# Expert gate and up as seven block products (Strassen-Winograd) of two batches, in two passes, with a narrow exact router

## The chip, the cores and the metric

The kernel is one program on one core of a Trainium2 chip. It owns a TensorE (matrix products, PE in the profile), a VectorE (DVE), a ScalarE (ACT), a GpSimd (POOL), a sync engine that issues the transfers (SP), 16 DMA engines, an SBUF and a PSUM of eight banks of 128 x 512 f32. The engines run their own instruction lists in order and meet by semaphores. The metric is the device time of one execution in microseconds (us); lower is better.

## What is computed

Four blocks in a row on x of 4 batches x 512 tokens x 512 features, each followed by x = layernorm(x + block(x)): a pooling attention, a dense gated layer (2048 wide), an attention over lags 0 to 3 with 16 heads of 128, and a layer of experts. The change is in the last:

```python
# x: (4, 512, 512); Wg, Wu: (8, 512, 512); Wd: (8, 512, 512); Wr: (512, 8)
weights = _golden_weights(x, Wr, temperature)      # from sigmoid(x @ Wr / temperature), per token and expert
gate = jnp.einsum('btd,edf->betf', x, Wg)
up   = jnp.einsum('btd,edf->betf', x, Wu)
h = jax.nn.silu(gate) * up
e_out = jnp.einsum('betf,efd->betd', h, Wd)
out = jnp.einsum('bte,betd->btd', weights, e_out)
```

All eight experts work on all tokens; the weights of tokens only scale what is added.

## The kernel before

**Products.** Each f32 operand is split into a high part (rounded to fp32r, by ScalarE's copy) and a low part (what is left, by a subtraction on GpSimd or VectorE). `product` (lines 44 to 46) adds high x high, high x low and low x high: three TensorE instructions, each of a stationary block of 128 x 128 and a moving one of 128 x 512, for each block of 128 of the contraction.

**Experts, class `Gated` (from line 635).** The 8 x 512 expert features are 16 units of 256. For a unit u and a batch t, `gate_up` computes gate and up of the two chunks of 128 features (f = 0, 1): four contraction blocks, three instructions each, into banks A and S0 (gate) and B and S1 (up). `silu` (ScalarE, line 761) takes gate from its bank, `chunk` (VectorE, line 791) multiplies it with up, `inner_hi` (ScalarE, 767) and `inner_lo` (GpSimd, 771) split the result. `down` multiplies it with the unit's down weights: four tiles of 128 tokens, six instructions each, into T, O, OP0, OP1; `add` (VectorE, 806) adds each tile to x in SBUF, scaled by the token's weight for the expert. TensorE's order is gate_up(u, t+1), down(u, t), and so on, so that each has a whole batch of time. Weights of a unit are loaded once (three transfers of 512 KB into one of two buffers), split once (1024 columns an operation: lines 684 and 689) and used for four batches.

**Rows.** `Turn` (line 424) transposes x by TensorE, batch by batch; `high` (ScalarE) and `low` (VectorE) make `xT_hi` and `xT_lo` straight from the bank.

**Router, class `Projection`.** Its 8 columns are padded to 128: per batch 12 instructions of 512 columns give 128 x 512 logits (`product_row`), ScalarE copies them, and four narrow f32 products with the identity (`turn_row`, line 866) turn them back to tokens. `Route` then computes the weights: a chain of some 30 small VectorE steps with sigmoid and exponentials on ScalarE, each with a table load (lines 909 to 914, 928 to 963).

**Around the change.** The order of all engines is written out by hand. The last steps of the lag stage overlap the start of the experts: out_projection of the last head, the scaling, residual and normalisation of each batch (`scale_rows`, `with_residual`, `statistics`, `normalise`), its turn, its router part. At the end `norm3` normalises and stores the batches, the last one tile by tile (`close`).

**Lag stage, for the rows.** Line 2197 is a VectorE product of two SBUF tensors (lag_cross), line 1947 a GpSimd sum (lag_square). They belong to no part that is changed.

Of the kernel before, what the change touches and what calls it, by code (L numbers as in the profile page):

```python
# [15 lines left out]
P = 128  # L16
# [15 lines left out]
def f32(ap):  # L32

    return ap.bitcast(F32)
# [778 lines left out]

class Projection:
# [64 lines left out]

class Route:  # L880
# [26 lines left out]
    def scalar(self, act):  # L907
        act.wait_ge(self.s_t, 1)
        act.activation(self.inh, self.out, ACT.Sigmoid, scale=self.inv_t).then_inc(self.s_inh, 1)
        act.wait_ge(self.s_dist, 1)  # L910
# [8 lines left out]

    def vector(self, dve):  # L920
# [3 lines left out]
        CENTER, LOWER, UPPER, E = self.CENTER, self.LOWER, self.UPPER, EXPERTS  # L924
        over = lambda t: t.unsqueeze(2).to_broadcast([P, NTT, E])
        step = Chain(dve, self.s_own).link
        dve.wait_ge(self.s_inh, 1)
        dve.tensor_scalar(dist, inh, CENTER, None, ALU.subtract).then_inc(self.s_dist, 1)
# [45 lines left out]
def layers(nc, mem, a, lag_b, saved, store):  # L974
# [13 lines left out]
    EUNITS = EXPERTS * EXPERT_WIDTH // UNIT  # L988
    WIDTH = KC * UNIT
    dense_w = (a["dense_gate"], a["dense_up"], a["dense_down"])  # L990
    expert_w = (a["expert_gate"], a["expert_up"], a["expert_down"])
    with phase(nc) as ctx:
# [4 lines left out]
        def overlay(prefix, entries):  # L997
# [3 lines left out]
            with ExitStack() as room:  # L1001
                for n, (what, words, dt) in enumerate(entries):
                    t = room.enter_context(nc.sbuf_tensor(f"{prefix}_{what or n}", [P, words], dt))
                    if what:
# [6 lines left out]
                                 for part in ("hi", "lo")])  # L1011
        for g in range(BATCH):
# [16 lines left out]
        with ExitStack() as room:  # L1029
# [8 lines left out]
                              for what, dt in (("raw", F32), ("w_hi", F32R), ("w_lo", F32R)) for m in range(3)]  # L1038
# [14 lines left out]
        middle = overlay("middle", [(None, 5 * WIDTH, F32), ("res00", HID, F32), ("res01", HID, F32), (None, 2 * WIDTH, F32),  # L1053
                                    ("res02", HID, F32), ("res03", HID, F32), ("router_f", HID, F32),
                                    ("router_hi", HID, F32R), ("router_lo", HID, F32R), ("res22", HID, F32),
                                    ("res23", HID, F32), (None, SEQ + 2 * WIDTH, F32), ("res10", HID, F32),
                                    ("res11", HID, F32), ("res12", HID, F32), (None, HID, F32), ("res13", HID, F32),
                                    ("res20", HID, F32), ("res21", HID, F32), (None, HID + 6 * WIDTH + SEQ, F32)]
                         + [(f"route{n}", NTT * EXPERTS, F32) for n in range(9)]
                         + [(f"route{n}", NTT, F32) for n in range(9, 13)])  # L1060
# [18 lines left out]
        residual = [[middle[f"res{p}{t}"] for t in range(TPB)] for p in (0, 1, 2, 1)]  # L1079
        router_f, router_parts = middle["router_f"], (middle["router_hi"], middle["router_lo"])  # L1080
# [7 lines left out]
        turn0, turn1, turn2 = (Turn(nc, f"turn{n}", mem) for n in range(3))  # L1088
# [4 lines left out]
        experts = Gated(nc, "experts", mem, places, gated_banks, expert_weight=expert_weight)  # L1093
        factors = Projection(nc, "factors", mem, a["head_factors"], 2 * HEADS, lag_a, HEADS, w_f, factor_parts,
                             factor_rows, OP, scale=0.5, by_feature=lag_b)
        router = Projection(nc, "router", mem, a["router"], EXPERTS, expert_weight, EXPERTS, router_f, router_parts,
                            router_f, OP)
# [33 lines left out]
        last_unit, last_batch = EUNITS - 1, BATCH - 1  # L1131
        last_step, before_last, third = Step(END), Step(END - 1), Step(END - 2)

        with nc.Block() as block:
            @block.sync
            def _(sp):
# [18 lines left out]
                def load_residual(g):  # L1155
                    for t in range(TPB):
                        j = g * TPB + t
                        sp.dma_start(residual[g][t], saved[:, j * HID:(j + 1) * HID]).then_inc(s_res[g % 2], 16)

# [40 lines left out]
                for f, l1, l2, l3 in slots():  # L1200
# [7 lines left out]
                    if f.b == 0:  # L1208
# [3 lines left out]
                        else:  # L1212
                            experts.load(sp, 0, expert_w)
                    if f.s == END - 1:
                        sp.wait_ge(s_save, BATCH * 16)
                        sp.wait_ge(s_op, (STEPS - BATCH) * TPB)
                        load_residual(0)
                    elif f.s == END:
                        sp.wait_ge(s_v, STEPS)
                        load_residual(1)  # L1220
# [13 lines left out]
                router.load(sp)  # L1234
# [1154 lines left out]
```

## Time and profile before

| | us |
|---|---|
| median of 3 executions | 2971.89 (2971.77 to 2972.51) |
| span of the profiled execution | 2969.9 |
| TensorE busy in it | 2949.0 (99%) |
| VectorE / ScalarE / GpSimd busy | 1819.7 / 1230.8 / 1143.3 |
| expert stage, from its first product to the last | 1891.45 to 2960.68 |

The profile is of one execution. A group of instructions has a line, an engine, what it writes and reads, a count, the busy time and the mean of one. TensorE's instructions overlap: the mean of one is its latency, the distance of two starts is what it costs. x8 in a timeline row means eight instructions merged; an f32 product counts twice.

### The profile page before, as it was taken

Reading aid. Unit: us, or ns where it says so; the run is one execution under the profiler, and the core shown is the slowest. Engines: PE = TensorE matmul, PEld = TensorE weight load, DVE = VectorE, ACT = ScalarE, POOL = GpSimd, SP = SyncE. Lnnn points to the kernel's source line nnn. Section 1 sums busy time; section 2 is a strip of 40 time slices with the busy share of each in tenths; the row PEclk is TensorE's granted clock in tenths of the full one; section 3 lists DMA queues with packets and bytes.
Section 4 is the critical chain, followed back from the end, with each engine's and each line's share of the span. In section 5 each row is a group of like instructions: output and inputs, shape, how many; then the busy total and the mean of one; then the engine's idle time right before and its main releaser. Section 6 shows DMA issues by size and latency. Waiting matters only on the chain. (4 is left out here: it accounts for less than half of the span.)

```text
span 2969.9 us, 38192 instructions
## 1 busy us (share of the span) xinstructions
PE 2949.0 (99%) x14014; PEld 2461.3 (83%) x14014; DVE 1819.7 (61%) x2571; ACT 1230.8 (41%) x2642; POOL 1143.3 (38%) x783
## 2 busy tenths in 40 slices
PE   9999999999999999999999999999999999999998
PEld 7887888888888888888888888788888888888887
DVE  6999333333699999999999999732222222222224
ACT  6555221212466666666666666622111111211112
POOL 6886322223344444444444444623222222322222
PEclk9999999999999999999999999999999999999999
DMA  3001100000222222223222222210100000010001
GB/s 133 1 22 45 43 22 22 22 22 8 92 62 66 67 61 72 61 63 77 71 69 64 61 72 79 65 64 22 43 22 22 22 22 22 22 43 22 0 1 57
DMA packets 62042, 135.39 MB, mean 46 GB/s; under 512 B 9248, under 2 KB 9632, under 8 KB 60832
## 3 DMA queue, kind: packets, MB, share of 16 engines
q1 hardware_dynamic: 61856, 132.95, 14.7%
q8 instruction: 112, 1.84, 0.3%
q14 instruction: 74, 0.61, 0.1%
HBM read 90.71 MB, written 8.65 MB: 33 GB/s over the span
## 5 line engine op out<-in xcount | busy, mean ns | idle before, releaser
L771 POOL TENSOR_TENSOR ffn_in_lo<-ffn_inner,ffn_in_hi 128x512 fp32r<-128x512 f32 x191 | 249.5, 1306 | 1076.7 <-ACT ffn_in_hi L767 1076.7
L767 ACT ACTIVATE ffn_in_hi<-ffn_inner 128x512 fp32r<-128x512 f32 x192 | 121.4, 632 | 538.8 <-DVE ffn_inner L791 354.9
L44 PE MATMUL S<-xT_hi,ffn_w_hi 128*128 128x512 f32 x768 | 299.3, 390 | 0.0
L46 PE MATMUL S<-xT_hi,ffn_w_lo 128*128 128x512 f32 x768 | 298.8, 389 | 0.0
L45 PE MATMUL S<-xT_lo,ffn_w_hi 128*128 128x512 f32 x768 | 298.8, 389 | 0.0
L791 DVE TENSOR_TENSOR ffn_inner<-B,ffn_gated 128x512 f32<-128x512 f32 x64 | 44.3, 692 | 293.2 <-PE B L46 283.8
L791 DVE TENSOR_TENSOR ffn_inner<-S,ffn_gated 128x512 f32<-128x512 f32 x64 | 44.3, 692 | 291.4 <-PE S L46 284.9
L1951 POOL TENSOR_TENSOR lag_rnorm<-lag_norm,minus_half 128x8 f32<-128x8 f32 x64 | 105.4, 1647 | 298.9 <-DVE lag_norm L2215 298.9
L44 PE MATMUL B<-xT_hi,lag_w_hi 128*128 128x512 f32 x512 | 206.6, 403 | 0.5 <-DVE lag_c L1997 0.5
L46 PE MATMUL B<-xT_hi,lag_w_lo 128*128 128x512 f32 x512 | 200.8, 392 | 0.0
L44 PE MATMUL A<-xT_hi,lag_w_hi 128*128 128x512 f32 x512 | 200.6, 392 | 0.0
L46 PE MATMUL A<-xT_hi,lag_w_lo 128*128 128x512 f32 x512 | 200.5, 392 | 0.0
L45 PE MATMUL A<-xT_lo,lag_w_hi 128*128 128x512 f32 x512 | 199.6, 390 | 0.0
L45 PE MATMUL B<-xT_lo,lag_w_hi 128*128 128x512 f32 x512 | 199.5, 390 | 0.0
L761 ACT ACTIVATE ffn_gated<-A 128x512 f32<-128x512 f32 x64 | 38.3, 598 | 369.0 <-PE A L46 369.0
L689 POOL TENSOR_TENSOR ffn_w_lo<-ffn_raw,ffn_w_hi 128x1024 fp32r<-128x1024 f32 x72 | 177.5, 2493 | 0.6 <-ACT ffn_w_hi L684 0.6
L2008 DVE SCALAR_TENSOR_TENSOR x_tok<-OP,lag_rnorm,x_tok 128x512 f32<-128x512 f32 x240 | 172.9, 742 | 0.0
L44 PEld LDWEIGHTS S<-xT_hi,ffn_w_hi 128*128 128x128 f32 x768 | 144.2, 188 | 30.1 <-DVE pool_mixed L397 0.3
L46 PEld LDWEIGHTS S<-xT_hi,ffn_w_lo 128*128 128x128 f32 x768 | 144.2, 188 | 29.9
L45 PEld LDWEIGHTS S<-xT_lo,ffn_w_hi 128*128 128x128 f32 x768 | 144.2, 188 | 29.8
L1997 DVE SCALAR_TENSOR_TENSOR lag_cv<-A,lag_conv,lag_cv 128x511 f32<-128x511 f32 (+2 forms) x192 | 142.9, 744 | 27.0 <-ACT lag_cv L1751 20.7
L44 PE MATMUL A<-xT_hi,ffn_w_hi 128*128 128x512 f32 x384 | 149.6, 390 | 2.0 <-DVE xT_lo L460 1.2
(439 smaller groups left out, 8078.9 us busy)
## 6 DMA issues: line engine op xcount, KB each, us to landing
lag_raw<-in_head_weights SPq DMA_DIRECT2D x64, 256.0 KB, 4.6
lag_b_row<-lag_b_scratch SPq DMA_DIRECT2D x64, 256.0 KB, 3.3
lag_rot_q<-lag_r SPq DMA_DIRECT2D x128, 128.0 KB, 2.3
lag_rot_k<-lag_r SPq DMA_DIRECT2D x128, 128.0 KB, 2.3
ffn_raw<-in_expert_gate SPq DMA_DIRECT2D x16, 512.0 KB, 3.6
ffn_raw<-in_expert_up SPq DMA_DIRECT2D x16, 512.0 KB, 4.5
ffn_raw<-in_expert_down SPq DMA_DIRECT2D x16, 512.0 KB, 5.3
ffn_raw<-in_dense_gate SPq DMA_DIRECT2D x8, 512.0 KB, 3.6
```

Of the source, the lines that this page charges most:

```text
L44: pe.matmul(out, lh, rh, start=first and k == 0, stop=False)
L45: pe.matmul(out, lh, rl, start=False, stop=False)
L46: done = pe.matmul(out, ll, rh, start=False, stop=last and k == n - 1)
L689: pool.tensor_tensor(self.w_lo[u % 2][m], self.flat[u % 2][m], f32(self.w_hi[u % 2][m]), ALU.subtract).then_inc(self.s_wlo, 1)
L761: ins = act.activation(self.gated[f], self.G[f], ACT.Silu)
L767: act.activation(self.in_hi[t % 2][:, f, :], self.inner[f], ACT.Copy).then_inc(self.s_hhi, 1)
L771: pool.tensor_tensor(self.in_lo[t % 2][:, f, :], self.inner[f], f32(self.in_hi[t % 2][:, f, :]), ALU.subtract).then_inc(self.s_hlo, 1)
L791: ins = dve.tensor_tensor(self.inner[f], self.U[f], self.gated[f], ALU.mult)
L1951: pool.tensor_tensor(rnorm[f.rbuf], norm2, half[:, 0:2 * TPB], ALU.pow).then_inc(s_rn, 1)
L1997: dve.scalar_tensor_tensor(out[:, shift:], src[:, 0:SEQ - shift], wj, out[:, shift:], op0=ALU.mult, op1=ALU.add).then_inc(done, 1)
L2008: dve.scalar_tensor_tensor(row, OP[t % 2], at(rnorm[st.rbuf], 2 * t), row, op0=ALU.mult, op1=ALU.add).then_inc(s_acc, 1)
```

## The change

**Seven products.** For a chunk of 128 features, two batches are taken together (a pass; two passes, so 32 chunks are done twice, q = 0 to 63). Gate and up of two batches are a 2 x 2 block matrix, the contraction is halved into 2 x 256, and `Paired` computes it by seven block products in the Winograd form, each of 2 x 3 instructions of 512 columns. Product 1, then 6, then 7, then 4 add into bank 0 of a set of three; ScalarE copies the bank to SBUF after 1, 6 and 7 (`snap`), and each next product waits for the copy. Product 2 is in bank 1; 5, then 3 in bank 2. VectorE adds a bank to a copy (`corner` 11, 22, 12), ScalarE's silu now works in SBUF, and `inner` multiplies gate and up. Chunks alternate between two sets of banks (A, B, S0 and S1, T, O); down has OP0 and OP1 only.

**Weight sums.** `sums` (four subtractions or additions of 256 columns, VectorE) makes S1 to S4 for each chunk; the seven weight blocks are split in three groups (512, 768, 512 columns).

**Rows.** `PairRows` copies the turned rows in f32 to SBUF, forms T1 to T3 and N4 from them (1024 wide, VectorE) and splits them, for the first pass at the start and again for the second at q = 30 and 31.

**Down.** The eight tiles of 128 tokens of a unit of two chunks are spread over two iterations, one tile after each of four products.

**Router.** `Router` takes its 8 columns as they are: per tile four exact f32 products of 128 x 128 rows with 128 x 8 weights, no split, no turning back. The route's steps now lie in iterations 2 and 3.

**Order.** Written out anew on all queues from the last lag step to the end.

```diff
+class Paired:
+    PARTS = {1: ("A11", "B11", 0), 2: ("A12", "B21", 1), 6: ("S2", "T2", 0), 7: ("S3", "T3", 0),
+             5: ("S1", "T1", 2), 4: ("A22", "N4", 0), 3: ("S4", "B22", 2)}
+    OPENS = (1, 2, 5)
+    GROUPS = ((0, 2), (2, 5), (5, 7))
+    def sums(self, eng, q):
+        eng.wait_ge(self.s_raw[q % 2], (q // 2 + 1) * 32)
+        part = lambda block: self.part(q, block)
+        eng.tensor_tensor(part("S1"), part("A21"), part("A22"), ALU.add).then_inc(self.s_sum, 1)
+        eng.tensor_tensor(part("S3"), part("A11"), part("A21"), ALU.subtract).then_inc(self.s_sum, 1)
...
+    def product(self, pe, p, q):
...
+        elif p in (6, 7, 4):
+            pe.wait_ge(self.s_snap, self.at["snap", {6: 1, 7: 2, 4: 3}[p], q])
+        elif p == 3:
+            pe.wait_ge(self.s_c, self.at["c", 22, q])
...
+        for k in range(2):
...
+            pe.matmul(out, w_hi, hi[:, k, :], start=first and k == 0, stop=False, skip_group_check=not first)
+            pe.matmul(out, w_hi, lo[:, k, :], start=False, stop=False, skip_group_check=not first)
+            done = pe.matmul(out, w_lo, hi[:, k, :], start=False, stop=k == 1, skip_group_check=not first)
...
+    def inner(self, dve, t, q):
+        dve.wait_ge(self.s_silu, self.at["silu", t, q])
+        if t == 0:
+            dve.wait_ge(self.s_p, self.at["p", 4, q])
+            up, gate, out = self.bank(0, q), self.slot(1, q), self.slot(1, q)
+        else:
+            dve.wait_ge(self.s_c, self.at["c", 22, q])
+            up, gate, out = self.slot(3, q), self.slot(2, q), self.slot(3, q)
+        dve.tensor_tensor(out, up, gate, ALU.mult).then_inc(self.s_in, 1)
...
+    def tiles(self, q, p):
...
+        elif q % 2:
+            after = {1: (4,), 2: (5,), 4: (6,), 3: (7,)}
+        else:
+            after = {4: (0,), 3: (1,), 6: (2,), 5: (3,)}
...
+    # Router
+        for t in range(TPB):
+            j = b * TPB + t
+            for k in range(KC):
+                last = pe.matmul(self.bank[:, j * EXPERTS:(j + 1) * EXPERTS], self.rows.rows[b][:, k, t * P:(t + 1) * P],
+                                 self.w_f[:, k * EXPERTS:(k + 1) * EXPERTS], start=k == 0, stop=k == KC - 1)
...
+    # TensorE
+                for q in range(1, last_chunk):
+                    experts.product(pe, 1, q + 1)
+                    downs(q, 1)
+                    experts.product(pe, 2, q + 1)
+                    downs(q, 2)
+                    if q == 2:
+                        pe.wait_ge(rows.s_copy, BATCH * TPB)
+                        router.product(pe, 2)
+                        router.product(pe, 3)
+                    experts.product(pe, 4, q)
+                    downs(q, 4)
+                    experts.product(pe, 3, q)
+                    downs(q, 3)
+                    experts.product(pe, 6, q + 1)
+                    downs(q, 6)
...
+                    experts.product(pe, 5, q + 1)
+                    downs(q, 5)
+                    experts.product(pe, 7, q + 1)
...
+    # ScalarE
+                for q in range(1, last_chunk):
+                    if q + 2 <= last_chunk:
+                        experts.split_hi(act, q + 2, 0)
+                    experts.snap(act, 1, q + 1)
...
+                        experts.split_hi(act, q + 2, 1)
+                    experts.silu(act, 0, q + 1)
...
+                    experts.high(act, 0, q)
...
+                    experts.silu(act, 1, q)
+                    if q + 2 <= last_chunk:
+                        experts.split_hi(act, q + 2, 2)
...
+                    experts.high(act, 1, q)
+                    experts.snap(act, 2, q + 1)
...
+                        experts.down_split_hi(act, q // 2)
+                    experts.snap(act, 3, q + 1)
...
+    # GpSimd
+                for q in range(1, last_chunk):
+                    if q + 2 <= last_chunk:
+                        experts.split_lo(pool, q + 2, 0)
+                        experts.split_lo(pool, q + 2, 1)
+                    experts.low(pool, 0, q)
+                    if q + 2 <= last_chunk:
+                        experts.split_lo(pool, q + 2, 2)
+                    experts.low(pool, 1, q)
+                    if q % 2 or q == last_chunk - 1:
+                        experts.down_split_lo(pool, q // 2)
...
+    # VectorE
+                for q in range(1, last_chunk):
+                    experts.corner(dve, 22, q)
...
+                        experts.sums(dve, q + 2)
+                    adds(q, 1)
+                    experts.corner(dve, 11, q + 1)
...
+                    adds(q, 2)
+                    experts.inner(dve, 0, q)
...
+                    adds(q, 4)
...
+                    experts.corner(dve, 12, q)
+                    adds(q, 3)
+                    experts.inner(dve, 1, q)
...
+                    adds(q, 6)
+                    adds(q, 5)
```

## Rows read from the trace of the kernel before

**Rows 1.** The page: TensorE's busy time, GpSimd's split of weights.
```profile
PE 2949.0 (99%) x14014; PEld 2461.3 (83%) x14014; DVE 1819.7 (61%) x2571; ACT 1230.8 (41%) x2642; POOL 1143.3 (38%) x783
...
L689 POOL TENSOR_TENSOR ffn_w_lo<-ffn_raw,ffn_w_hi 128x1024 fp32r<-128x1024 f32 x72 | 177.5, 2493 | 0.6 <-ACT ffn_w_hi L684 0.6
```

**Rows 2.** Busy time by stretch: us, PE, PEld, DVE, ACT, POOL, clock, DMA.
```profile
1945.00:2945.00 1000.00, 1000.00 (x4413) 828.29 (x4413) 284.99 (x420) 198.30 (x297) 266.06 (x171) 1.00 0.07 25
```

**Rows 3.** Timeline of TensorE, expert stage: start, duration, instruction.
```profile
2300.70 0.39 PE L46 MATMUL OP<-ffn_w_hi,ffn_in_lo 128*128 128x512 f32 x1
2300.92 0.39 PE L44 MATMUL OP<-ffn_w_hi,ffn_in_hi 128*128 128x512 f32 x1
...
2307.49 0.39 PE L46 MATMUL B<-xT_hi,ffn_w_lo 128*128 128x512 f32 x1
```

**Rows 4.** Timeline of TensorE, the router's product and its turning back.
```profile
1907.75 0.49 PE L44 MATMUL OP<-xT_hi,middle_router_hi 128*128 128x512 f32 x1
...
1910.62 0.39 PE L44 MATMUL A<-xT_hi,ffn_w_hi 128*128 128x512 f32 x1
...
1917.81 0.96 PE L866 MATMUL OP<-ident,middle_router_f 128*128 128x8 f32 x8
1918.62 0.49 PE L44 MATMUL OP<-xT_hi,middle_router_hi 128*128 128x512 f32 x1
```

**Rows 5.** Timeline of the other engines, expert stage.
```profile
2301.12 0.75 DVE L806 SCALAR_TENSOR_TENSOR x_tok<-OP,expert_weight,x_tok 128x512 f32<-128x512 f32 x1 [0.61 <-PE OP L46]
...
2307.98 0.69 DVE L791 TENSOR_TENSOR ffn_inner<-B,ffn_gated 128x512 f32<-128x512 f32 x1 [4.75 <-PE B L46]
2308.70 0.63 ACT L767 ACTIVATE ffn_in_hi<-ffn_inner 128x512 fp32r<-128x512 f32 x1 [2.90 <-DVE ffn_inner L791]
2309.41 1.29 POOL L771 TENSOR_TENSOR ffn_in_lo<-ffn_inner,ffn_in_hi 128x512 fp32r<-128x512 f32 x1 [9.59 <-ACT ffn_in_hi L767]
```

**Rows 6.** Timeline: operations in a row on ScalarE and on VectorE.
```profile
1909.10 0.63 ACT L767 ACTIVATE ffn_in_hi<-ffn_inner 128x512 fp32r<-128x512 f32 x1
1909.62 2.93 ACT L550 ACTIVATE x_tok<-x_tok,norm_bias,norm_rstd 128x512 f32<-128x512 f32 x4
...
1957.89 1.40 DVE L806 SCALAR_TENSOR_TENSOR x_tok<-OP,expert_weight,x_tok 128x512 f32<-128x512 f32 x2
```

**Rows 7.** Tile lag_cross (durations min/median/max), and VectorE beside GpSimd, lag stage.
```profile
L2197 DVE TENSOR_TENSOR lag_cross<-lag_c,lag_sin x64: 685/1740/1828, 803.4 to 1872.9; 128x512 f32<-128x512 f32 x64
...
839.87 1.83 DVE L2197 TENSOR_TENSOR lag_cross<-lag_c,lag_sin 128x512 f32<-128x512 f32 x1
...
839.86 1.28 POOL L1947 TENSOR_TENSOR lag_square<-lag_square 128x512 f32<-128x512 f32 x1
...
1855.67 0.69 DVE L2197 TENSOR_TENSOR lag_cross<-lag_c,lag_sin 128x512 f32<-128x512 f32 x1
...
1855.77 1.75 POOL L1947 TENSOR_TENSOR lag_square<-lag_square 128x512 f32<-128x512 f32 x1
```

**Rows 8.** TensorE at the entry: a start after a wait; busy time by stretch.
```profile
1891.45 0.50 PE L44 MATMUL A<-xT_hi,ffn_w_hi 128*128 128x512 f32 x1 [1.16 <-DVE xT_lo L460]
...
1930.00:1934.00 4.00, 3.59 (x22) 2.84 (x21) 1.64 (x3) 1.60 (x3) 0.23 (x1) 1.00 0.00 0
```

**Rows 9.** Timeline of ScalarE and VectorE at the entry: normalise, table load, route.
```profile
1904.36 2.93 ACT L550 ACTIVATE x_tok<-x_tok,norm_bias,norm_rstd 128x512 f32<-128x512 f32 x4 [2.03 <-POOL norm_bias L543]
...
1944.71 1.28 ACT L913 ACT_TABLE_LOAD   x1
...
1946.61 0.29 DVE L932 TENSOR_TENSOR middle_route<-middle_route 128x128 f32<-128x128 f32 x1 [1.81 <-ACT middle_route L914]
...
1955.36 1.17 DVE L963 TENSOR_TENSOR expert_weight<-middle_route 128x128 f32<-128x128 f32 x1
```

**Rows 10.** The end: TensorE's last product; busy time of the last stretch.
```profile
2960.29 0.39 PE L726 MATMUL OP<-ffn_w_hi,ffn_in_lo 128*128 128x512 f32 x1
...
2965.00:2969.00 4.00, 0.00 (x0) 0.00 (x0) 0.55 (x1) 0.01 (x1) 0.38 (x1) 0.50 0.53 197
```

More of the change, by code:

```diff
@@ L1503, in _ @@
-                experts.gate_up(pe, last_unit, last_batch, (1,))
-                experts.close(pe, last_unit, last_batch)
+                rows.turn(pe, 1, [S0, O, OP0, S0], norm_2.s_row, lambda t: pe.wait_ge(*(
+                    (rows.s_copy, TPB), (s_ylo, STEPS), (s_acc, STEPS * TPB), (rows.s_copy, TPB + 1))[t]))
+                router.product(pe, 0)
+                router.product(pe, 1)
+                for p in (5, 6, 7):
+                    experts.product(pe, p, 0)
+                    experts.product(pe, p, 1)
@@ new lines, in _, with downs @@
+                rows.turn(pe, 2, [OP0, OP1, OP0, OP1], norm_2.s_row, lambda t: pe.wait_ge(router.s_c, 1), (0, 1))
+                experts.product(pe, 4, 0)
+                experts.product(pe, 3, 0)
+                rows.turn(pe, 2, [OP0, OP1, OP0, OP1], norm_2.s_row,
+                          lambda t: pe.wait_ge(rows.s_copy, 2 * TPB + t - 1), (2, 3))
+                def downs(q, p):
+                    for n in experts.tiles(q, p):
+                        experts.down(pe, experts.unit(q), n)
@@ L1506, in _ @@
+                experts.product(pe, 4, last_chunk)
+                downs(last_chunk, 4)
+                experts.product(pe, 3, last_chunk)
+                downs(last_chunk, 3)
+                for n in range(2 * TPB):
+                    experts.down(pe, last_unit, n)
             @block.scalar
@@ new lines, in _ @@
+                experts.snap(act, 1, 0)
+                experts.snap(act, 1, 1)
+                experts.silu(act, 0, 0)
+                experts.silu(act, 0, 1)
+                rows.copy(act, 1)
+                rows.high(act, 0, "T1")
+                rows.high(act, 0, "T2")
+                scale_rows(3)
+                rows.high(act, 0, "T3")
+                experts.snap(act, 2, 0)
+                rows.high(act, 0, "N4")
+                experts.snap(act, 2, 1)
+                rows.high(act, 0, "B22")
@@ L2240, in _ @@
                 mean_squares(3)
-                experts.chunk(dve, 0, 0, 0)
                 accumulate(last_step, 0)
                 accumulate(last_step, 1)
+                experts.corner(dve, 11, 0)
+                accumulate(last_step, 2)
+                accumulate(last_step, 3)
+                experts.corner(dve, 11, 1)
+                rows.sum(dve, 0, "T1")
+                dve.wait_ge(router.s_p, 1)
+                rows.sum(dve, 0, "T2")
+                rows.low(dve, 0, "T1")
+                router.take(dve, 0, 1)
@@ L2252, in _ @@
+                rows.low(dve, 0, "B22")
+                experts.corner(dve, 22, 0)
+                experts.sums(dve, 2)
+                experts.inner(dve, 0, 0)
+                experts.corner(dve, 12, 0)
                 statistics(3)
                 norm_2.aggregate(dve, 3)
-                experts.chunk(dve, 0, 1, 1)
-                turn2.low(dve, 3)
-                experts.chunk(dve, 0, 2, 0)
-                router.take(dve, 0, 3)
-                dve.wait_ge(router.s_c, 1)
-                route.vector(dve)
```

671 lines of the change are left out of this document (467 added, 204 removed).

## The prediction

> **What bounds the kernel now.** I read the page first: TensorE is busy 99% of the span, every other engine 61% or less [rows 1]. Then the busy time by stretch: from 1945 to 2945 us, nearly the whole expert stage, TensorE is busy all 1000 us with 4413 products at full clock, while VectorE has 285 us of work, ScalarE 198 and GpSimd 266 [rows 2]. So the expert stage costs its number of TensorE instructions, one each 0.2266 us (1000/4413). The 390 ns of a product in the groups is its latency and no price: starts lie 0.22 to 0.23 us apart, from one down tile to the next too, while each lasts 0.39 [rows 3]. Work taken from TensorE is saved one for one, as long as nothing makes it wait. So the question is what newly waits.
>
> **What is removed.** Gate and up of one unit (256 features) and one batch are 2 x 2 x 4 x 3 = 48 products of 512 columns; 16 units x 4 batches make 3072. In the change a chunk of 128 features in a pass over two batches is seven block products of 2 x 3 = 6; 64 chunks x 42 = 2688. Down stays at 64 x 24 = 1536. Saved: 384 x 0.2266 = 87.0 us. The router was four times 12 products, 2.87 us each (1907.75 to 1910.62), and four narrow turns of 0.81 us (1917.81 to 1918.62), together 14.7 us [rows 4]. Now it is 64 exact f32 products with 8 columns; the narrow turn is the same shape, four in 0.81 us, so 64 x 0.2025 = 13.0: saved 1.7 us. The turns of x stay.
>
> **What is added beside TensorE, and where it gets late.** In the steady loop one iteration q holds seven products and four down tiles, 11 slots of 6 x 0.2266 = 1.36 us, 14.96 us in all. I laid out an odd q from its start, with these prices: result to VectorE 0.04 (an addition at 2301.12 behind the product of 2300.70), a VectorE operation on 512 columns 0.69, to ScalarE 0.03, a ScalarE copy 0.63, to GpSimd 0.08, a GpSimd subtraction 1.29 [rows 5]; two ScalarE operations in a row start 0.52 apart, two VectorE ones some 0.65 (two in 1.40, one lasts 0.75) [rows 6]. A slot's result is there 0.16 after the slot (0.39 - 0.23). The order on TensorE is 1(q+1), d4, 2(q+1), d5, 4(q), d6, 3(q), d7, 6(q+1), 5(q+1), 7(q+1).
> - Product 3(q) is slot 7: result at 9.68. Corner 12 on VectorE ends at 10.41, silu on ScalarE starts 10.44, the last weight split starts 10.97 and ends 11.60, GpSimd starts its low half at 11.68 and holds on until 12.97.
> - d7 is slot 8: result at 11.04, its addition starts 11.08, and the next VectorE operation, `inner(1, q)`, at 11.74. It has two SBUF inputs.
> - ScalarE's `high(1, q)` waits for that inner, and `snap(2, q+1)` is queued behind `high(1, q)`. Product 7(q+1), slot 11, due at 13.60, waits for that snapshot.
>
> Now what two SBUF inputs on VectorE do beside a GpSimd operation: lag_cross of line 2197 takes 1.74 us in the median of its 64, where alone it takes 0.69. At 839.87 it starts 0.01 after GpSimd's lag_square and ends 0.56 after it. The other way round, at 1855.67, VectorE is first by 0.10: it takes 0.69 and GpSimd 1.75 instead of 1.29 [rows 7]. Whoever starts first holds the other off. By my times GpSimd is first by 11.74 - 11.68 = 0.06 us, more than the 0.01 that sufficed in the trace. Then inner ends at 12.97 + 0.55 = 13.52, high starts 13.55, the snapshot 14.07 and ends 14.67, TensorE starts 14.72 and loses another 0.11 (the first product after a wait lasts 0.50, not 0.39 [rows 8]): 1.2 us per odd iteration. For q = 3 to 61 that is 30 x 1.23 = 36.9 us. If VectorE wins, high starts 12.46, the snapshot ends 13.58, and only the restart of 0.11 is left at most, 3.3 us. In even iterations the same meeting occurs, but product 3 is slot 5, the snapshot ends near 12, and 7 is due at 13.60: no wait. The Trainium skill (GPSIMD Engine Reference, 8. Key points) says that GpSimd shares its SBUF interfaces with VectorE and contends with instructions that have two SBUF inputs. By that rule the meeting costs something here, and the trace agrees; a sum without it would be 2924.5, with it 2958.1.
>
> Everything else in the loop has room: 4(q) needs snapshot 3 (ready 0.8, due 2.7 or 5.4), the two low halves of the inner are ready 1.5 us or more ahead of their down tiles, the doubled weight splits cost ScalarE some 7 and GpSimd some 9 us of 15 (GpSimd: 2.49 per 1024 columns [rows 1]), and each weight buffer is free two iterations ahead of its use.
>
> **Entry.** The last lag steps already fill VectorE and ScalarE. Laid out in the same way by the old rows [rows 8, 9], from the turn of batch 0 at 1887.4 on:
> - The rows are copied, then split 1024 wide (ScalarE about 1.1, two of 0.52 apart; VectorE about 1.2): the first product starts at 1892.9, not 1891.45: 1.4 us.
> - out_projection(2, 3) waits for x's additions, behind statistics (four of 0.6) and its small steps: 1.7.
> - The turn of batch 1 waits for normalise (2.93) 1.9; its third tile uses OP0 and waits for the last additions, which are queued on VectorE behind corner 11, which waits for a snapshot behind normalise and the weight splits on ScalarE; the fourth waits for a copy: 5.3 more. Together 7.2.
> - T3's low half behind statistics(2) holds product 7(0): 2.9. The turn of batch 2 behind the splits and snapshot: 1.2.
> - q = 1 holds normalise(3) in ScalarE's queue ahead of snapshot 2: 4. q = 2: sigmoid and back, two table loads of 1.28 ahead of snapshot 2: 2.9. q = 3: the route's steps behind its exponentials take 9.9 us (1946.61 to 1956.53 [rows 9]) and stand ahead of the additions that free the down banks: third down tile late by 8.
> Sum 29 us, where the old kernel waits 0.4 in the 4 us around 1932 [rows 8] and hardly elsewhere after 1892. Each step is good to a few us: 12 to 40.
>
> In these gaps the clock may fall: at the end of the kernel the granted clock is 0.50 once TensorE has stopped for 4 us [rows 10], that is 1.2 GHz, where it is 1.00 (2.4 GHz) before. Of 9 us near 1907 TensorE has only 1.8 us of work. Each us done at the lower level costs another; I take 2, bounds 0 and 5.
>
> **Change of pass** (q = 30 and 31). Six 1024-wide splits and sums, 1.2 us each and more if held by GpSimd, come ahead of the additions: d6 late by 2.2 and product 7(32) by 2.9. I take 6, bounds 0 and 12. **End.** In the last iteration 4(63) stands right behind 7(63), so its snapshot is not covered: 1.0. The close is as before, 9 us behind the last product at 2960.29 [rows 10].
>
> **Sum** against the profiled execution, whose 2969.9 is 2.0 below the median 2971.89: 2969.9 - 87.0 - 1.7 + 29 + 2 + 6 + 36.9 + 1.0 = 2956.1, plus 2.0 = **2958.1 us**.
>
> **Rivals.**
> - VectorE wins the meeting, or it falls elsewhere: 2958.1 - 36.9 + 3.3 = 2924.5. For it: the margin is 0.06 us out of seven handoffs, none of which I know for a silu from SBUF. And the gated product of line 791, with three waits, starts 0.10 behind its product, not 0.04 (2307.98 behind 2307.49); if corner 12, with two, did so, GpSimd would start at 11.74 as well. Against: the addition, with two waits, starts after 0.03 [rows 3, 5].
> - The entry is worse: normalise, copies, snapshots and the route catch each other and it reaches 40, the pass 12: 2958.1 + 11 + 6 = 2975.1, no change. Against: TensorE has products of two chunks to lay in between.
> - Slower: each product of six opens with two or three waits; if such a wait, though long fulfilled, shows the weight load as a restart does (0.11 us), 434 products in 62 iterations cost 48: 3006. It decides against the change from 0.05 us each on. Against: down tiles have a wait of their own each now, and their starts stay 0.22 to 0.23 apart [rows 3].
> - The change doesn't do what it says (TensorE's count falls by less, as other work comes in): about 2972 plus the entry. The diff leaves little room for it.
>
> **Chances.** Forecast 0.50, VectorE wins 0.33, worse entry 0.09, slower by the waits 0.06, no saving 0.02. A measurement of this kernel tells about 0.2% (6 us) from no change. Faster by more: 0.50 + 0.33 + 0.03 of the third = 0.86; within 0.2%: 0.05; slower: 0.06 + 0.02 + 0.01 = 0.09. The range takes the first two cases with part of their bounds: below the second case 13 for the entry and 2 for the clock, above the first 12 for entry and pass: 2909 to 2970.
>
> **What would show it.** Right: about 384 products fewer on the blocks; VectorE's inner with two SBUF inputs near 1.8 us and TensorE waiting 1.2 us on ScalarE's copy of the bank once in about 31 us; gaps of 20 us and more between the last lag product and the fourth chunk. Wrong: that inner at 0.69 in odd iterations; waits ahead of products other than 7; a start to start of more than 0.23 at the head of each product.

## The result, and the profile after

The changed kernel is slower: 3031.72 us (four runs, 3029.33 to 3032.63), against 2971.83 of before on the same chip. The ratio is 1.020, 95% interval 1.0185 to 1.0214. The forecast was 2958.1 with a range of 2909 to 2970: it missed by 74 us, and on the wrong side.

| | before | after |
|---|---|---|
| median | 2971.83 | 3031.72 |
| span of the profiled execution | 2969.9 | 3027.5 |
| TensorE busy | 2949.0 (99%), 14014 instructions | 2913.7 (96%), 13678 |
| VectorE / ScalarE / GpSimd busy | 1819.7 / 1230.8 / 1143.3 | 2172.9 / 1456.5 / 1416.3 |

TensorE has 336 instructions fewer, as counted in the forecast (384 products, the old router's 48 and its 16 f32 turns, the new router's 64 f32 products added; f32 ones count twice), but it is no longer busy all the time. Below are the page, the busy time by stretch and the lists of waits; for before, [rows 1] and [rows 2] stand against them. First the page (the second row is the chain of work that ended last, by engine):

```profile
PE 2913.7 (96%) x13678; PEld 2403.9 (79%) x13678; DVE 2172.9 (72%) x3017; ACT 1456.5 (48%) x3020; POOL 1416.3 (47%) x967
...
PE 80%; DVE 6%; DMA 5%; POOL 4%; ACT 3%; issue 2%; SPq 1%; DVEq 0%; POOLq 0%; ACTq 0%
```

Busy time by stretch (us, PE, PEld, DVE, ACT, POOL, clock, DMA):

```profile
1913.00:1927.00 14.00, 14.00 (x67) 14.00 (x66) 3.80 (x5) 5.20 (x8) 0.13 (x1) 0.50 0.12 38
1927.00:1932.00 5.00, 5.00 (x13) 3.84 (x13) 4.96 (x12) 1.06 (x1) 0.00 (x0) 0.50 0.00 0
1965.00:1969.00 4.00, 4.00 (x36) 3.88 (x34) 0.69 (x1) 1.40 (x3) 2.51 (x2) 1.00 0.00 0
1969.00:1971.00 2.00, 2.00 (x15) 2.00 (x15) 0.00 (x0) 0.00 (x0) 0.00 (x0) 0.70 0.00 0
1971.00:1975.00 4.00, 4.00 (x20) 4.00 (x21) 0.00 (x0) 0.00 (x0) 0.00 (x0) 0.50 0.00 0
2500.00:2900.00 400.00, 373.10 (x1603) 297.68 (x1602) 242.31 (x334) 162.13 (x262) 205.53 (x138) 1.00 0.16 54
```

The waits of ScalarE and of TensorE (who waited <- for whom: us in total, times, longest):

```profile
ACT middle_down_hi L1007 <- DMA middle_down_raw<-in_expert_down: 107.5, 29, 4.3
...
PE A L1035 <- ACT middle_slot L1068: 59.2, 58, 1.9
...
PE OP L44 <- POOL middle_down_lo L1012: 7.6, 29, 0.3
```

In the steady loop, at full clock, 400 us hold 1603 products where 1765 would fit at 0.2266, so 37 us are lost to waits; in [rows 2] none were. ScalarE waits 29 times for a transfer that I had not laid out, and DMA is 5% of the chain that ended last. The timeline of one odd iteration shows both waits, the forecast one and the missed one, by engine (in brackets how long the engine sat idle before the instruction and what ended it; SPq is the queue that issues transfers):

```profile
2212.52 0.47 PE L1035 MATMUL A<-xT_hi,middle_w_hi 128*128 128x512 f32 x1 [1.04 <-ACT middle_slot L1068]
...
2217.43 0.47 PE L1035 MATMUL A<-xT_hi,middle_w_hi 128*128 128x512 f32 x1 [0.56 <-ACT middle_slot L1068]
...
2219.32 0.50 PE L44 MATMUL OP<-middle_down_hi,middle_in_hi 128*128 128x512 f32 x1 [0.28 <-POOL middle_down_lo L1012]
...
2209.46 1.76 DVE L1102 TENSOR_TENSOR middle_slot<-middle_slot 128x512 f32<-128x512 f32 x1
...
2211.79 0.58 ACT L1068 ACTIVATE middle_slot<-A 128x512 f32<-128x512 f32 x1
2215.74 1.06 ACT L1007 ACTIVATE middle_down_hi<-middle_down_raw 128x1024 fp32r<-128x1024 f32 x1 [3.37 <-DMA middle_down_raw<-in_expert_down]
2216.71 0.58 ACT L1068 ACTIVATE middle_slot<-A 128x512 f32<-128x512 f32 x1
...
2209.39 1.29 POOL L992 TENSOR_TENSOR middle_w_lo<-second_raw,middle_w_hi 128x512 fp32r<-128x512 f32 x1 [1.89 <-ACT middle_w_hi L987]
...
2211.56 0.43 SPq L958 DMA_DIRECT2D middle_down_raw<-in_expert_down  x1
```

GpSimd's split starts 0.07 ahead of `inner(1, q)`, which takes 1.76 instead of 0.69, and product 7 waits 1.04: as forecast. Then the down weights of the unit are requested at 2211.56, ScalarE's split of them can start at 2215.74, and the snapshot of product 7 (the copy that frees the bank for product 4) stands behind that split. So product 4 waits, 0.56 us here and 1.0 on average, and the down tile after it waits for GpSimd's half.

### The profile page after: what moved, and what is told of

Its sections match the earlier page's. It is cut to its first block, busy times and chain, and to the rows that moved or that the text cites. A ratio compares the mean times of both kernels' runs of the same rounds, so it can differ in the third digit from the quotient of the medians.

```text
span 3027.5 us, 39522 instructions
## 1 busy us (share of the span) xinstructions
PE 2913.7 (96%) x13678; PEld 2403.9 (79%) x13678; DVE 2172.9 (72%) x3017; ACT 1456.5 (48%) x3020; POOL 1416.3 (47%) x967
## 4 chain that ended last, share of the span: by engine, by line
PE 80%; DVE 6%; DMA 5%; POOL 4%; ACT 3%; issue 2%; SPq 1%; DVEq 0%; POOLq 0%; ACTq 0%
PE OP L44 7%; PE OP L45 7%; PE OP L46 7%; PE B L44 5%; PE A L44 5%; PE A L46 5%; PE A L45 5%; PE B L46 5%; PE B L45 5%; DMA middle_down_raw<-in_expert_down 4%; POOL middle_down_lo L1012 2%; PE S L1035 2%; PE S L1671 2%; PE S L1037 2%; PE S L1036 2%
## 5 line engine op out<-in xcount | busy, mean ns | idle before, releaser
L1111 DVE SCALAR_TENSOR_TENSOR x_tok<-OP,expert_weight,x_tok 128x512 f32<-128x512 f32 x252 | 188.3, 748 | 127.2 <-PE OP L46 127.2
L992 POOL TENSOR_TENSOR middle_w_lo<-second_raw,middle_w_hi 128x512 fp32r<-128x512 f32 (+1 forms) x96 | 141.6, 1476 | 231.6 <-ACT middle_w_hi L987 231.6
L771 POOL TENSOR_TENSOR ffn_in_lo<-ffn_inner,ffn_in_hi 128x512 fp32r<-128x512 f32 x64 | 85.6, 1338 | 336.5 <-ACT ffn_in_hi L767 336.5
L1083 POOL TENSOR_TENSOR middle_in_lo<-middle_slot,middle_in_hi 128x512 fp32r<-128x512 f32 x128 | 167.0, 1305 | 132.0 <-ACT middle_in_hi L1079 132.0
L44 PE MATMUL OP<-middle_down_hi,middle_in_hi 128*128 128x512 f32 x496 | 198.0, 399 | 19.9 <-DVE x_tok L1111 12.3
L45 PE MATMUL OP<-middle_down_lo,middle_in_hi 128*128 128x512 f32 x496 | 194.5, 392 | 0.0
L46 PE MATMUL OP<-middle_down_hi,middle_in_lo 128*128 128x512 f32 x496 | 194.3, 392 | 0.0
L992 POOL TENSOR_TENSOR middle_w_lo<-middle_raw,middle_w_hi 128x512 fp32r<-128x512 f32 (+1 forms) x96 | 158.1, 1648 | 56.6 <-ACT middle_w_hi L987 53.9
L1035 PE MATMUL A<-xT_hi,middle_w_hi 128*128 128x512 f32 x256 | 106.4, 416 | 61.9 <-ACT middle_slot L1068 59.2
L1035 PE MATMUL S<-xT_hi,middle_w_hi 128*128 128x512 f32 x384 | 151.2, 394 | 3.2 <-ACT middle_slot L1068 2.9
```

What stands on the lines that cost most here:

```text
L44: pe.matmul(out, lh, rh, start=first and k == 0, stop=False)
L45: pe.matmul(out, lh, rl, start=False, stop=False)
L46: done = pe.matmul(out, ll, rh, start=False, stop=last and k == n - 1)
L771: pool.tensor_tensor(self.in_lo[t % 2][:, f, :], self.inner[f], f32(self.in_hi[t % 2][:, f, :]), ALU.subtract).then_inc(self.s_hlo, 1)
L992: pool.tensor_tensor(self.w_lo[q % 2][:, out], self.raw[q % 2][:, of], f32(self.w_hi[q % 2][:, out]), ALU.subtract).then_inc(self.s_wlo, 1)
L1035: pe.matmul(out, w_hi, hi[:, k, :], start=first and k == 0, stop=False, skip_group_check=not first)
```

## The experiments

All times are medians, measured beside the kernel before (2971.6 to 2972.3); a ratio is to it. "After" is the changed kernel. Each heading names the kernel that an edit was put on; `...` in a diff marks lines left out.

**e1, on after: the down weights' transfer one iteration earlier.**

```diff
-                    if q > 5 and q % 2:
-                        sp.wait_ge(experts.s_dlo, (q - 5) // 2)
-                        experts.load_down(sp, (q - 5) // 2, a["expert_down"])
+                    if q > 5 and q % 2 == 0:
+                        sp.wait_ge(experts.s_dlo, (q - 4) // 2)
+                        experts.load_down(sp, (q - 4) // 2, a["expert_down"])
```

> The transfer of each unit's down weights is issued one chunk earlier (behind the load of an even chunk), nothing else. Theory: in the changed kernel that transfer is issued only 0.9 us after GpSimd's last weight split of an odd iteration and lands 4 us later; ScalarE waits 3 to 4.3 us for it with snapshot 3 queued behind, and product 4 of the next chunk waits for the snapshot. If so ScalarE's wait for the transfer goes to 0, two iterations take 31.2 us instead of 33.1 and the time falls by 29 x 1.9 = 55 us to some 2977. Rival (the shared port of VectorE and GpSimd, or the waits at product 7, cost it all, and the late transfer lies beside them): down by less than 10, above 3020.

Measured: 2975.58 (2974.31 to 2977.49), ratio 1.0013 [1.0003, 1.0022]. This one move is worth 56.1 us; the transfer was the missed term. ScalarE's waits for it are gone. What is left is 30 waits of TensorE, 28 of them 1.04 us long:

```profile
PE A L1035 <- ACT middle_slot L1068: 33.6, 30, 2.6
```

**e2, on after: VectorE's `inner(1, q)` ahead of the additions of the tile behind product 3, the transfer left late.**

```diff
                     experts.corner(dve, 12, q)
+                    experts.inner(dve, 1, q)
                     adds(q, 3)
-                    experts.inner(dve, 1, q)
```

> VectorE does the inner product with two SBUF inputs ahead of the addition of the down tile, so that it starts ahead of GpSimd's weight split; the late down transfer stays. Theory of two waits in a row: inner takes 0.69 instead of 1.76, product 7 no longer waits, but product 4 of the next chunk waits as long as before in absolute time, since its snapshot stands behind the transfer, which hangs on GpSimd's split: 0 to 5 us gained, above 3025. Rival (the two waits add): 30 x 1.2 = 36 us, 2996.

Measured: 3047.49 (3040.5 to 3055.7), ratio 1.0256 [1.0237, 1.0276]: 16 us slower than after, which neither theory had. The theory of two waits in a row has the waits right: they don't add. TensorE's listed waits for the snapshot and for GpSimd's half are 70.1 us (66.1 and 4.0) where after has 66.8 (59.2 and 7.6). But there are 31 waits for the snapshot, up to 3.6 us in one piece, instead of 58 of up to 1.9, and behind 14 of them in the loop the products run at the lower level. The line of the list of waits, and windows around one of them (it ends at 2532.69):

```profile
PE A L1035 <- ACT middle_slot L1068: 66.1, 31, 3.6
```

```profile
2528.00:2532.00 4.00, 2.20 (x10) 1.50 (x8) 0.00 (x0) 1.00 (x2) 0.00 (x0) 1.00 0.40 155
2532.00:2536.00 4.00, 3.31 (x8) 2.67 (x9) 3.36 (x3) 1.55 (x4) 3.79 (x2) 0.57 0.00 0
2536.00:2540.00 4.00, 4.00 (x19) 3.28 (x18) 3.42 (x7) 2.59 (x4) 2.50 (x2) 1.00 0.01 4
```

The window from 2532 to 2536, behind the wait of 2.5 us, holds eight products where the next one holds nineteen. In the loop 127 wide products start 0.43 us apart (8 in after), some 25 us more; the 41 gaps fewer save some 11 (0.27 each beyond the list, as worked out below), and the waits are 3.3 longer: 17 us, where 16 were measured. Two short waits had been cheaper than one long one.

**e3, on after: both edits.** 

> Both edits together: the earlier down transfer and the inner product ahead of the addition. Theory: two iterations take 22 x 1.36 = 29.9 us plus at most 0.2, so 55 + 33 us less than the changed kernel, about 2943, below the kernel before. Rival (the held VectorE is no cause of its own, another wait takes its place): no more than 5 us below the run with the earlier transfer alone.

Measured: 2937.96 (2937.22 to 2938.41), ratio 0.9887 [0.9871, 0.9904], 37.6 us below e1 (the prediction had 30 x 1.23 = 36.9). From 2500 to 2900 TensorE is busy all 400 us, with 1766 products:

```profile
2500.00:2900.00 400.00, 400.00 (x1766) 331.21 (x1765) 230.87 (x353) 182.13 (x289) 218.56 (x148) 1.00 0.18 57
```

**e4, on after: two extra wide products behind every four narrow ones of the router of batches 2 and 3** (their result is used by nothing).

```diff
+            if b > 1:
+                x = self.rows.mem["xT_hi"][0]
+                for n in range(2):
+                    pe.matmul(self.spare_bank, x[:, 0, 0:P], x[:, 0, :], start=True, stop=True)
```

> Behind each of the eight router tiles of batches 2 and 3 TensorE does two extra products of 512 columns into a free bank (16 x 0.227 = 3.6 us of added work). Theory (32 narrow f32 products in a row let the granted clock fall to 0.5 although TensorE never stops): the clock stays at 1.00 over the router's products, which take 6.3 instead of 9.7 us, and the 11 products behind them 0.23 instead of 0.43 us: 5.5 us less for 3.6 us of work, 2 us gained in all. Rival (the clock falls for another reason, at that time): 3.6 to 7 us lost, and the clock again at 0.5 from 1970 to 1980 us.

Measured: 3033.99 (two runs), 2.3 us more. The granted clock was 1.00 until 1969, 0.65 from 1969 to 1971 and 0.50 after it, as in after: so much wide work doesn't hold it. The loss is less than the 3.6 us of work added, but the expectation of a steady clock fell; whether more wide work would hold it was not tried.

**e5, on e3: three quarters of the router's products of batches 2 and 3 left out.** 

> The kernel of e3 (2937.96 us), with the router's products of batches 2 and 3 cut from four contraction blocks to one: 8 narrow f32 products instead of 32, so the router's logits of those batches are incomplete. In e3 those 32 take 8.9 us (1962.77 to 1971.69), where at full clock they would take 6.5, and the 8 products behind them start 0.43 us apart instead of 0.227. If only their price counts, 24 x 0.2025 = 4.9 us are saved: 2933.1. If the narrow products also cool the clock, 8 of them take 1.6 us (saved 7.3) and the products behind them run warm (saved 1.6): about 2929.

Measured: 2928.70 (2927.53 to 2931.59), 9.3 us below e3 for 24 products. At full clock they cost 4.9. Of the other 4.4, the trace of e3 shows 4.0 as the clock's: its 32 narrow products took 8.9 us instead of 6.5, and the 8 products behind them started 0.43 us apart; in e5 the narrow products and those behind them run at the upper level.

**e6, on e3: the entry's order on two engines.** The high and low halves of T1 move ahead with the copies.

```diff
-                experts.split_hi(act, 1, 1)
-                experts.split_hi(act, 1, 2)
                 norm_2.normalise(act, 1)
+                rows.copy(act, 1)
...
+                rows.high(act, 0, "T1")
+                experts.split_hi(act, 1, 1)
                 experts.silu(act, 0, 0)
                 experts.silu(act, 0, 1)
-                rows.copy(act, 1)
-                rows.high(act, 0, "T1")
+                experts.split_hi(act, 1, 2)
...
                 accumulate(last_step, 1)
-                experts.corner(dve, 11, 0)
                 accumulate(last_step, 2)
                 accumulate(last_step, 3)
+                rows.sum(dve, 0, "T1")
+                experts.corner(dve, 11, 0)
                 experts.corner(dve, 11, 1)
-                rows.sum(dve, 0, "T1")
+                rows.low(dve, 0, "T1")
```

> The kernel of e3, with the order at the entry changed on two engines: on VectorE the four additions of the last lag step stand ahead of corner 11 of chunks 0 and 1, and on ScalarE the normalisation of batch 1 and its four copies stand ahead of the weight splits and the silu. In e3 the turn of batch 1 waits 1.5 us on the normalisation and 3.4 us on those additions, and the router starts at 1911.86. My theory that the wait is the queue's order and nothing else: the router starts near 1906 and the kernel ends 5 to 6 us earlier, 2932.5. Rival, the wait moves on (the sums of the turned rows, the snapshots): 2936 to 2938. If also the clock, which sees a shorter gap, falls less in the router: another 3 to 7 us, down to 2926.

Measured: 2929.98 (2929.81 to 2930.84), ratio 0.9859 [0.9845, 0.9874], 8.0 us below e3. The router starts at 1906.09 instead of 1911.86 and takes 10.8 us instead of 13.5, since its first 3 us run at full clock. Both waits ahead of the router are gone, so they were the order of two queues. The busy time by stretch shows the clock fall under the router's products, with TensorE never idle:

```profile
1908.00:1909.00 1.00, 1.00 (x11) 1.00 (x10) 1.00 (x1) 0.00 (x0) 0.07 (x1) 1.00 0.61 231
1909.00:1910.00 1.00, 1.00 (x7) 1.00 (x7) 1.00 (x3) 0.82 (x1) 0.00 (x0) 0.55 0.08 31
1910.00:1911.00 1.00, 1.00 (x6) 1.00 (x6) 1.00 (x2) 1.00 (x3) 0.00 (x0) 0.50 0.00 0
```

**e7, on e3: the first unit's down tiles two to three products later.**

```diff
-            after = {1: (0, 1), 2: (2, 3), 4: (4, 5), 3: (6, 7)}
+            after = {4: (0, 1), 3: (2, 3), 6: (4, 5, 6, 7)}
...
                     experts.corner(dve, 22, q)
+                    if q == 3:
+                        adds(q, 4)
...
-                    adds(q, 4)
+                    if q != 3:
+                        adds(q, 4)
```

> The kernel of e3, with the eight down tiles of the first unit in iteration 3 moved back by two to three products, and on VectorE the additions of its first two tiles ahead of the weight sums. In e3 TensorE waits up to 6.3 us there for an addition that stands behind the route's steps (they end at 1993.6). By my layout product 3 of chunk 3 waits 3.1 us for corner 22, which also stands behind the route, and the tiles follow with 0.4: saved about 3 us, 2935. Rival: the wait only changes its name, 2938.

Measured: 2938.79 (2937.51 to 2939.36): no gain, the rival. The wait of 6.3 us for the addition became one of 2.8 for corner 22 and one of 2.5 for an addition, both behind the route's steps on VectorE.

**e8, on e3: e6, e7, and twelve wide products between the router's batches 0 and 1.** 

> e6 and e7 together, and TensorE's router products of batch 1 moved behind product 5 of chunks 0 and 1, so that 12 wide products stand between the two narrow groups. If the savings add: 2937.96 - 5.5 - 3 = 2929.5. If the wide products between give the clock back for the second group (16 products at 0.2 instead of 0.42 us): 2926. If the clock stays at its lower level over both groups: 2929.5 or more.

Measured: 2933.00 (2928.07 to 2933.24), no better than e6. The clock was back (1.00 from 1916 to 1918, 0.67 to 1920), so that the second group of 16 took 4.4 us where at 0.42 each it would take 6.7. But TensorE waited 2.6 us behind it, for VectorE's low half of T2, and the next twelve products ran at 0.50: the wait took the gain.

**e9, on e1: GpSimd's operation moved instead of VectorE's** (and the split on ScalarE that feeds it).

```diff
                     experts.silu(act, 1, q)
-                    if q + 2 <= last_chunk:
-                        experts.split_hi(act, q + 2, 2)
...
                     experts.high(act, 1, q)
                     experts.snap(act, 2, q + 1)
+                    if q + 2 <= last_chunk:
+                        experts.split_hi(act, q + 2, 2)
...
                     experts.low(pool, 0, q)
+                    experts.low(pool, 1, q)
                     if q + 2 <= last_chunk:
                         experts.split_lo(pool, q + 2, 2)
-                    experts.low(pool, 1, q)
```

> The kernel of e1 (2975.58 us), with VectorE's order as it was (the additions of tile 3 ahead of the inner product of batch 1) and GpSimd's operation moved out of the way instead: the last weight split of a chunk stands behind the snapshot of product 7 on ScalarE, and its low half behind the low half of the inner product on GpSimd. If the loss of 1.1 us in each odd iteration is GpSimd holding off VectorE's product of two SBUF tensors, that product takes 0.69 instead of 1.76 us and the waits of product 7 (33.6 us in e1) go: about 2942. Rival: what e3 gained came from moving the product ahead of one addition in VectorE's queue; then nothing changes here, 2975. Between them: ScalarE's queue is shorter by one split of 0.52, so with the holding off unchanged the waits would fall by about half a us each: 2960.

Measured: 2946.06 (2945.10 to 2946.48), ratio 0.9913 [0.9900, 0.9927], 29.5 us below e1 with VectorE's order untouched. The durations of `inner(1, q)` by tile (all 64 chunks; minimum/median/maximum in ns), first in e1, then in e9:

```profile
L1102 DVE TENSOR_TENSOR middle_slot<-middle_slot x64: 678/1759/1760, 1946.6 to 2950.4; 128x512 f32<-128x512 f32 x64
```

```profile
L1102 DVE TENSOR_TENSOR middle_slot<-middle_slot x64: 678/681/1007, 1946.4 to 2921.7; 128x512 f32<-128x512 f32 x64
```

1759 ns in the median became 681, and TensorE's 30 waits went (2.8 us in all are left on that line). So it was GpSimd's operation, not the place in VectorE's queue. e9 stays 8.1 us above e3. In its odd iterations the snapshot is just late: at 2686.05 product 7 starts 0.35 us behind the instruction before it and the next follows 0.31 later, where 0.23 is the distance elsewhere. The list of waits doesn't show this, since TensorE counts as busy for 0.39 us from a start; from 2500 to 2900 e9 has 1751 products and e3 1766.

**e10, on e6: the router of batches 2 and 3 turned round**, 8 columns stationary, 512 rows moving, ScalarE's copy, and eight narrow products back.

```diff
+        for k in range(KC):
+            last = pe.matmul(bank[0:EXPERTS, :], self.w_f[:, k * EXPERTS:(k + 1) * EXPERTS], self.rows.rows[b][:, k, :],
+                             start=k == 0, stop=k == KC - 1)
...
```

> The kernel of e6 (2929.98 us), with the router of batches 2 and 3 turned round: four f32 products of 8 stationary columns with 512 moving ones per batch, two copies of 8 x 512 by ScalarE, and eight narrow products that turn them back, in place of 32 narrow f32 products with 8 moving columns (9.5 us in e6, of which the last 5.5 and the 12 products behind them at a granted clock of 0.50). My theory: the clock falls because of the narrow moving side, and holds in the wide form, which then costs about 6.8 + 1.6 us and leaves the products behind it at 0.227 us: 9.5 + 2.5 - 8.4 = 3.5 us saved, 2926.5. Rival: the clock falls in the wide form too, or the turning back cools it: 2930 to 2935.

Measured: 2928.33 (2923.72 to 2931.65), ratio 0.9850 [0.9837, 0.9864]. Timeline of TensorE (the second row is the turning back), and busy time by stretch while the wide form runs and behind it:

```profile
1954.10 7.03 PE L1231 MATMUL OP<-middle_rows,middle_router 128*8 128x512 f32 x16
...
1964.01 1.95 PE L1245 MATMUL OP<-ident,turned_spare 8*128 8x8 f32 x16
```

```profile
1959.00:1961.00 2.00, 2.00 (x5) 0.27 (x3) 0.00 (x0) 0.00 (x0) 0.00 (x0) 1.00 0.00 0
1961.00:1963.00 2.00, 2.00 (x9) 1.61 (x9) 0.00 (x0) 1.11 (x2) 0.00 (x0) 1.00 0.00 0
```

The same sums in wide form leave the clock at 1.00, over 7 us and behind them. The price is near what was laid out (9.0 us, 8.4 expected). Of the expected gain of 3.5 us 1.7 shows, less than the runs of e10 differ among themselves, so no gain is shown: product 7 of chunk 3 now waits 4.3 us for its snapshot, where e6 waited 1.9.

**e11, on e10: batches 0 and 1 as well.** 

> The kernel of e10 (2928.33 us) with the router of batches 0 and 1 turned round as well: two groups of four wide f32 products, two copies of 8 x 512, eight narrow products behind product 5 of chunks 0 and 1. In e6 the 32 narrow products of these batches take 10.8 us (1906.09 to 1916.86), with the granted clock at 0.50 from 1909 on, and some 14 products behind them start 0.43 us apart. In e10 the wide form cost 7.0 us and the turning back 1.9, at 1.00. If the clock holds here too: 10.8 + 2.8 - 8.9 = 4.7 us saved, 2923.6. Rival, a new wait (the copies stand in ScalarE's queue, the sums of the rows behind the second wide group): 2926 to 2930.

Measured: 2930.04 (2929.65 to 2930.52). That is the rival. The clock holds under the router's products (1.00 until 1918), then TensorE waits 2.6 us for the low half of T2, and the next twelve products run at 0.50, 0.43 us apart.

**e12, on e11: the sums and low halves ahead of the rest on VectorE.** 

> The kernel of e11 (2930.04 us) with VectorE's and ScalarE's order behind the router changed: the sum T2 waits for the router's first wide group alone, T3's sum for the second, both low halves stand ahead of the logits' copy and of the statistics of batch 2, and T3's high half ahead of the scaling of batch 3. In e11 TensorE waits 2.6 us for T2's low half (product 6 of chunk 0 starts at 1920.65, 2.6 us behind the turned logits), the clock falls to 0.50 there and 13 products start 0.43 us apart. My theory: the wait goes (2.6) and with it the clock's fall (13 x 0.2 = 2.6), and the normalisation of batch 2 comes some 3 us earlier: 2925, between 2922 and 2927. Rival: the turn of batch 2 or the snapshots behind it take the wait over, 2928 to 2930.

Measured: 2928.52 (2927.38 to 2929.82), ratio 0.9855 [0.9839, 0.9872]. That wait is gone and the clock is 1.00 until 1930, but snapshots (0.8 and 1.3) and the copies of the turn of batch 2 (3.0) take it over: between expectation and rival. e6, e10 and e12 can't be told apart; each is 1.4 to 1.5% faster than before.

## Why the prediction was wrong

The kernel came out 74 us above the forecast, outside the range and slower where faster was forecast. By the prediction's own steps, against the profiled span (3027.5 where the sum had 2956.1, 71 us more):

- **What is removed.** Right: with the waits gone (e3) 400 us hold 1766 products, 0.2265 each.
- **The meeting of GpSimd and VectorE.** Right, and shown from two sides. 37.6 us (e1 to e3) and 29.5 (e1 to e9) against 36.9. GpSimd came first by 0.07 us, where 0.06 was forecast from seven handoffs; the prediction itself called that margin thin. The gain shows only once the transfer is early: with the late one, e2 gained nothing. The listed wait is 1.04 us; each gap costs some 0.27 more than the list has, 0.16 of latency that counts as busy and 0.11 of the restart. The Trainium skill (Trainium Architecture — The Big Picture, What this means for kernel authors) calls the port pair that VectorE and GpSimd share an exclusive lock and not a split of bandwidth. The trace agrees in that GpSimd's 1.29 us are not lengthened and VectorE's product ends 0.54 us behind them (2211.22 and 2210.68). Its own 0.69 would not quite fit in there, so how exactly the two change over is open.
- **The step that failed: "each weight buffer is free two iterations ahead of its use".** It is so for the chunk's weights. The down weights have one buffer, and it was free long before: GpSimd's split of the unit before ended at 2186.66. But their request stands on SP's queue behind the next chunk's, which waits for GpSimd's last split of the chunk's weights and went out at 2210.70, when that ended. So the down weights were requested at 2211.56, and from there to ScalarE's start it took 4.2 us (2215.74). Because the snapshot of product 7 is queued behind that split, a late weight stopped a product that doesn't use it. The prediction put this at nothing, having looked at who frees a buffer and not at when the request is issued. By the list, 58 waits of 59.2 us, of which the meeting has 29 x 1.04, leave 29 of 1.0; with 0.26 for the down tile and two restarts of 0.27 that is 1.8 per odd iteration, 52 us. e1, which moves only the request, measured 56.1. The prediction's own sign of being wrong, waits ahead of products other than 7, is these.
- **Entry, waits.** 29 forecast; the 12 listed waits between 1885 and 2010 sum to 25.3. The list leaves out some 0.27 us for each (3 us in all), and before has about as much of its own there (1.28, 0.33, 0.16 and 1.16 from 1884 to 1892), so the two cancel. The third down tile was late by 7.6 (8 forecast), the turn of batch 1 waited 1.5, 3.4 and 0.7 (5.6 in all, 7.2 forecast).
- **Entry, router.** Mis-sized: 13.0 forecast from the narrow turn of [rows 4], four in a row at full clock; the 64 took 13.5 (1913.09 to 1926.60) and 9.7 (1965.60 to 1975.28), 23.2 in all. The swap that was to save 1.7 us cost 8.5.
- **Entry, clock.** Mis-sized: 2 forecast, bounds 0 and 5. 49 wide products started 0.43 us apart, at the lower level (1.2 GHz), instead of 0.227: 9.8 us. The Trainium skill (TensorE: Matmul & The Clock Gate, Wait — 56ns, not 53.3ns?) gives 426.7 ns for 512 columns at that level. The trace agrees with its 0.43 us.
- **Change of pass.** ScalarE's splits of the down weights start 41.66 us apart over it, 33.07 elsewhere: 8.6 instead of 6, in bounds. **End.** Product 4(63) waited 0.78, with the restart 1.0, as forecast.

56.1 for the transfer, 10.2 for the router, 7.8 for the clock, 2.6 for the pass and -3.7 for the waits make 73.0, where the span has 71 and the median 74. Only the first is shown by a run that changes it alone; the others are read from the trace of after, and e5, e6 and e10 show that router and clock belong together.

The rival "VectorE wins the meeting" gave 2924.5; e3, which is that kernel with the transfer mended, took 13.5 us more, somewhat less than router and clock have there (22.4 against 13.0 for the router, and 47 products at the lower level, 9.4 us, against 2 forecast: 16.8).

So slower had a chance of 0.09, and most of it (0.06) for another reason, waits long fulfilled at the head of each product. Those cost nothing: where TensorE doesn't wait, starts at the head of a product are 0.23 apart as well. (That rival would have decided against the change from 0.032 us each on, 13.9 us over 434 products, not from 0.05.)

## What to carry to other kernels

Lay out transfers like operations: issue, what the issue waits for, and arrival, and then ask which unrelated work is queued behind the first instruction that needs the data. When an engine gets new work with two SBUF inputs, write down which GpSimd operation is running when it starts; moving either one decided a per cent here (e3, e9). Price narrow products by a stretch that is as long as the new one, not by four in a row, and after each mend look where the wait goes next: of the 3 to 5 us that e7, e8, e11 and e12 were each hoped to bring, at most 1.5 arrived.

## What the runs showed of the hardware

- The granted clock fell from 1.00 to 0.50 while TensorE was never idle and ran only f32 products of 128 x 128 stationary values with 8 moving columns, in after at 1969 and in e6 at 1909 (at 1913 in after it was at 0.50 already, behind waits). Such a product costs 0.20 us at the upper level and 0.42 at the lower. With 512 moving columns and 8 stationary ones the clock stayed at 1.00 (e10, e11). Two wide products behind every four narrow ones did not hold it (e4); with twelve wide ones between two groups of 16 it was back for the second group (1.00 from 1916 to 1918 in e8). What exactly the chip counts was not settled.
- About the same waiting time cost 16 us more in 31 pieces of up to 3.6 us (e2) than in 58 of up to 1.9 (after). Behind 14 of those in the loop, between 1.84 and 3.6 us long, the clock was at the lower level; behind others of up to 2.36 us it was not, so the length alone doesn't decide.
- A VectorE product of two SBUF tensors that starts 0.07 us behind a GpSimd operation of 1.29 takes 1.76 instead of 0.69. This befell more than half of the 64 in e1, where the median is 1759 ns.
- A transfer of 512 KB that was requested 0.9 us behind two of 384 KB reached the waiting ScalarE operation 4.2 us after its issue (after, 2211.56 to 2215.74).
